# Four chained attention layers: the narrow value products of a job on four column groups, the column bias through a product of diagonals, and the order of the fills moved

### What does this kernel compute?

```python
def _L0_xattn_ref(x, cond, wq, wk, wv, wo, norm_w):          # and L3
    xn = rmsnorm(x, norm_w)
    q = (xn @ wq).reshape(B, T, N_HEADS, HEAD_DIM)
    k = (cond @ wk).reshape(B, S, N_KV_HEADS, HEAD_DIM)
    v = (cond @ wv).reshape(B, S, N_KV_HEADS, HEAD_DIM)
    qg = q.reshape(B, T, N_KV_HEADS, n_rep, HEAD_DIM)
    scores = jnp.einsum('btgrd,bsgd->bgrts', qg, k) * scale
    attn = jax.nn.softmax(scores.astype(jnp.float32), axis=-1).astype(q.dtype)
    out = jnp.einsum('bgrts,bsgd->btgrd', attn, v).reshape(B, T, N_HEADS * HEAD_DIM)
    return residual + out @ wo

def _L1_xattn_ref(hidden_states, encoder_hidden_states, mask_A, mask_B, Wq, Wk, Wv, Wo, bo,
                  token_indices_A, token_indices_B):          # and L2
    ...
    logits = jnp.einsum('bhqd,bhkd->bhqk', q, k) * scale
    col_bias = jnp.zeros((HW, T), logits.dtype)
    col_bias = col_bias.at[:, token_indices_A].set((-SUPPRESS * suppress_A_in)[:, None])
    col_bias = col_bias.at[:, token_indices_B].set((-SUPPRESS * suppress_B_in)[:, None])
    probs = jax.nn.softmax(logits + col_bias[None, None, :, :], axis=-1)
    out = jnp.einsum('bhqk,bhkd->bhqd', probs, v)
    ...
    return out @ Wo + bo + residual
```

### What does the change do?

The value products of a narrow job are no longer made half by half, on two column groups each: both halves' products are made together when the second half's turn comes, on four column groups. The copies of the transposes get a buffer for each half. The column bias is made from four diagonals (the identity times a per-partition hit) and one product with the matrix of 1/128, which runs as a fill named "bias"; the large compare and reduction go, and with them the wait of the loads of contexts 2 and 3 (and so of all loads behind them). A narrow job's bias is a broadcast zero. The split of weight piece 0 stands behind the first maxima, those of pieces 6 and 7 one turn later. In the last eight halves ACT makes the second transposed copy, between its two groups of exponentials. ACT rounds context 1 in place of POOL; the narrow keys are held in kn_lo in place of kn_raw. The table of fills is moved, mostly to later turns.

```diff
 FILLS = {
     -1: ["kn0.0"],
-    0: ["vn0", "k0.0"], 1: ["kn1.0", "k0.1", "k0.2"], 2: ["k0.3", "v0.0"], 3: ["v0.1", "v0.2", "vn1"],
-    4: ["v0.3", "k1.0"], 5: ["k1.1", "k1.2"], 6: ["k1.3", "v1.0"], 7: ["v1.1", "v1.2"],
-    8: ["v1.3", "k2.0"], 9: ["k2.1"], 10: ["k2.2", "kn0.3"], 11: ["k2.3", "vn2"], 12: ["v2.0"], 13: ["v2.1"],
-    14: ["v2.2", "k3.0"], 15: ["v2.3"], 16: ["k3.1"], 17: ["k3.2"], 18: ["k3.3"], 19: ["v3.0"], 20: ["v3.1"],
-    21: ["v3.2"], 22: ["v3.3", "kn1.3"],
-    24: ["k4.0"], 25: ["k4.1", "kn2.0"], 26: ["k4.2", "vn3"], 27: ["k4.3", "v4.0"], 28: ["v4.1"], 29: ["v4.2", "kn3.0", "v4.3"],
-    30: ["k5.0"], 31: ["k5.1", "k5.2"], 32: ["k5.3"], 33: ["v5.0", "v5.1"], 34: ["v5.2"], 35: ["v5.3", "k6.0"],
-    36: ["k6.1"], 37: ["k6.2", "k6.3"], 38: ["v6.0", "v6.1"], 39: ["v6.2", "v6.3"],
-    44: ["kn2.3"], 45: ["k7.0"], 46: ["k7.1"], 47: ["k7.2"], 48: ["k7.3"], 50: ["v7.0"], 51: ["v7.1"],
-    52: ["v7.2"], 53: ["v7.3", "kn3.3"],
+    0: ["vn0"], 1: ["k0.0", "kn1.0"], 2: ["k0.1", "k0.2"], 3: ["k0.3", "v0.0"], 4: ["vn1", "v0.1"],
+    5: ["v0.2", "bias"], 6: ["v0.3", "k1.0"], 7: ["k1.1", "k1.2"],
+    8: ["k1.3"], 9: ["v1.0"], 10: ["v1.1", "kn0.3"], 11: ["v1.2", "vn2"], 12: ["v1.3", "k2.0"], 13: ["k2.1"],
+    14: ["k2.2"], 15: ["k2.3", "v2.0"], 16: ["v2.1", "k3.0"], 17: ["k3.1"], 18: ["v2.2", "k3.2"], 19: ["v2.3"],
+    20: ["k3.3"], 21: ["v3.0"], 22: ["v3.1"], 23: ["v3.2", "kn1.3"],
+    24: ["v3.3"], 25: ["k4.0", "kn2.0"], 26: ["k4.1", "vn3"], 27: ["k4.2"], 28: ["k4.3"], 29: ["v4.0", "kn3.0"],
+    30: ["v4.1", "v4.2"], 31: ["v4.3"], 32: ["k5.0", "k5.1"], 33: ["k5.2"], 34: ["k5.3", "v5.0"], 35: ["v5.1"],
+    36: ["v5.2", "v5.3"], 37: ["k6.0"], 38: ["k6.1", "k6.2"], 39: ["k6.3", "v6.0"],
+    41: ["v6.1"], 43: ["kn2.3", "v6.2"], 44: ["v6.3"], 45: ["k7.0"], 46: ["k7.1"], 47: ["k7.2"], 48: ["k7.3"],
+    50: ["v7.0"], 53: ["v7.1", "kn3.3"], 55: ["v7.2"], 57: ["v7.3"],
 }
...
-        probsT = sb("probsT", [P, 2, BANK])
+        probsT = sb("probsT", [P, 2, 2, BANK])
...
+        def late_copy(o):
+
+            return valid(o) and o >= 2 * NJOBS - 8
...
             piece(5)
-            sp.wait_ge(bias_made, 1)
             context(2)
             context(3)
...
-                pool.wait_ge(c_loaded[p], 16)
-                nc.gpsimd.tensor_copy(c_hi[:, p], c_in[p]).then_inc(rest_rounded, 1)
+                if p > 1:
+                    pool.wait_ge(c_loaded[p], 16)
+                    nc.gpsimd.tensor_copy(c_hi[:, p], c_in[p]).then_inc(rest_rounded, 1)
                 pool.wait_ge(rest_rounded, p)
                 nc.gpsimd.tensor_tensor(c_lo[:, p], c_in[p], c_hi[:, p].bitcast(F32),
                                         ALU.subtract).then_inc(rest_split, 1)
...
-                    if i > 1:
-                        act.wait_ge(kn_split, i)
-                    nc.scalar.activation(kn_raw[:], source[:, 0:PAIR], ACT.Copy).then_inc(fill_read[bank], 1)
+                    if i >= 2:
+                        before = KN_ORDER[i - 2]
+                        last = max(n for n, (l, b) in enumerate(JOBS) if f"kn{b // 2}.{l}" == before)
+                        act.wait_ge(kd_made, 2 * narrow_index(last) + 2)
+                    nc.scalar.activation(kn_lo[:, i % 2], source[:, 0:PAIR], ACT.Copy).then_inc(fill_read[bank], 1)
...
                 for name in FILLS.get(o - 1, [])[1:]:
-                    fill_out(name)
+                    if name != "bias":
+                        fill_out(name)
                 if valid(o):
                     exponentials(o, 0)
+                if late_copy(o - 2):
+                    act.wait_ge(pt_full[1], o - 1)
+                    nc.scalar.activation(probsT[:, o % 2, 1, :], pt_ps[1][:], ACT.Copy).then_inc(pt_read[1], 1)
+                if valid(o):
                     exponentials(o, 1)
...
+            act.wait_ge(c_loaded[1], 16)
+            nc.scalar.activation(c_hi[:, 1], c_in[1], ACT.Copy).then_inc(rest_rounded, 1)
...
             def match_tokens():
 
-                dve.wait_ge(keys_made, 1)
                 dve.wait_ge(tokens_loaded, 16)
-                setup(nc.vector.tensor_copy(key_f, key_i[:]))
                 setup(nc.vector.tensor_copy(tok_f[:, :, 0:2], tok_i[:]))
 
                 setup(nc.vector.tensor_scalar(tok_f[:, :, 2:4], tok_f[:, :, 0:2], float(S), None, ALU.add))
-                shape = [P, LAYER_MASKS, S, 4]
-                setup(nc.vector.tensor_tensor(equal, key_f.unsqueeze(1).unsqueeze(3).broadcast_to(shape),
-                                              tok_f[:].unsqueeze(2).broadcast_to(shape), ALU.is_equal))
+                setup(nc.vector.tensor_scalar(tok_f[:], tok_f[:], key_index, None, ALU.is_equal))
+                setup(nc.vector.tensor_reduce(hits[:].rearrange("p l m -> p (l m)"), tok_f[:], mybir.AxisListType.X, ALU.max))
+                setup(nc.vector.tensor_scalar(only_a[:], hits[:, :, 1], -1.0, 1.0, ALU.mult, ALU.add))
+                setup(nc.vector.tensor_tensor(only_a[:], only_a[:], hits[:, :, 0], ALU.mult))
+                for j in range(4):
+                    on = hits[:, j, 1:2] if j < 2 else only_a[:, j - 2:j - 1]
+                    nc.vector.tensor_scalar(diagonals[:, j, :], identity, on, None, ALU.mult).then_inc(diagonals_made, 1)
 
             def column_bias():
 
-                setup(nc.vector.tensor_reduce(hits, equal, mybir.AxisListType.X, ALU.max))
-                of_mask = hits.rearrange("p (l m) s -> p m l s", m=2)
-                setup(nc.vector.tensor_scalar(suppress[:], mask, -SUPPRESS, SUPPRESS, ALU.mult, ALU.add))
-                setup(nc.vector.tensor_scalar(free, of_mask[:, 1], -1.0, 1.0, ALU.mult, ALU.add))
-                setup(nc.vector.tensor_tensor(free, free, of_mask[:, 0], ALU.mult))
-                setup(nc.vector.tensor_scalar(col_bias[:, 0:2, :], of_mask[:, 1], suppress[:, 1:2], None, ALU.mult))
+                bank = fill_bank("bias")
+                setup(nc.vector.tensor_scalar(suppress[:], mask, -SUPPRESS * C, SUPPRESS * C, ALU.mult, ALU.add))
+                dve.wait_ge(fill_full[bank], fill_count("bias"))
+                columns = fill_ps[bank][:].rearrange("p (j s) -> p j s", j=4)
+                setup(nc.vector.tensor_scalar(col_bias[:], columns[:, 0:2], suppress[:, 1:2], None, ALU.mult))
                 setup(nc.vector.scalar_tensor_tensor(
-                    out=col_bias[:, 0:2, :], in0=free, scalar=suppress[:, 0:1], in1=col_bias[:, 0:2, :],
+                    out=col_bias[:], in0=columns[:, 2:4], scalar=suppress[:, 0:1], in1=col_bias[:],
                     op0=ALU.mult, op1=ALU.add))
+                dve.sem_inc(fill_read[bank], 1)
                 dve.sem_inc(bias_made, 1)
...
-                bias = col_bias[:, 2 if l in NARROW else l - 1, :]
+                bias = no_bias[:].broadcast_to([P, S]) if l in NARROW else col_bias[:, l - 1, :]
...
-                nc.vector.tensor_copy(probsT[:, side, :], pt_ps[side][:]).then_inc(pt_read[side], 1)
+                nc.vector.tensor_copy(probsT[:, o % 2, side, :], pt_ps[side][:]).then_inc(pt_read[side], 1)
...
                     transposes_out(o - 2, 0)
-                    transposes_out(o - 2, 1)
+                    if not late_copy(o - 2):
+                        transposes_out(o - 2, 1)
+                if o == 0:
+                    split_piece(0)
                 if valid(o):
                     inverse_sums(o, 0)
                 if o in (0, 1, 2):
                     split_piece(o + 1)
                 if o == 3:
                     match_tokens()
-                if o == 4:
+                if o == 5:
                     column_bias()
-                if o in (5, 6):
-                    split_piece(o + 1)
-
-            nc.vector.memset(col_bias[:, 2, :], 0.0)
+                if o in (6, 7):
+                    split_piece(o)
...
-            split_piece(0)
...
+                elif name == "bias":
+                    pe.wait_ge(diagonals_made, 4)
+                    last = nc.tensor.matmul(out[:], mean_w[:], diagonals.rearrange("p j s -> p (j s)"), start=True, stop=True)
...
             def weighted_values(n, h):
                 o = 2 * n + h
                 l, b = job(n)
-                if n > 0 and (h == 0 or l not in NARROW):
+                if l in NARROW and h == 0:
+                    return
+                if n > 0:
                     pe.wait_ge(v_read, uses(n, h) - 1)
-                if h == 0 and n > 0:
+                if n > 0 and (h == 0 or l in NARROW):
                     pe.wait_ge(y_read, n)
                 for side in range(2):
                     pe.wait_ge(pt_read[side], o + 1)
...
                     i = narrow_index(n)
                     pe.wait_ge(vn_made, i + 1)
                     for r in range(REP):
-                        for side in range(2):
-                            rows = slice(32 * (2 * h + side), 32 * (2 * h + side) + 32)
+                        for g in range(KV_HEADS):
```

(48 more changed lines are left out.)

### Where does the old version spend its time?

How to read it: one execution, slowest core, us unless ns; L and a number is a source line. 1 busy time by engine, 2 the same in 40 slices (tenths; PEclk the granted TensorE clock), 3 DMA queues, 4 the chain that set the end, 5 groups by cost and what they waited for, 6 DMA issues and landing times.

```text
span 408.1 us, 10552 instructions
## 1 busy us (share of the span) xinstructions
PE 380.6 (93%) x3552; PEld 331.2 (81%) x3552; DVE 278.2 (68%) x1430; ACT 265.8 (65%) x1143; POOL 206.7 (51%) x238
## 2 busy tenths in 40 slices
PE   7999596999999999989999999999999999987775
PEld 6877495899899988968868878888999898866564
DVE  3769955456555756578668877668757756688983
ACT  4585657586657657557477777688777656655870
POOL 5766643254323334468476676345333334567841
PEclk9599898999999999999999999999999999999989
DMA  8700150000000000000000000000000000000000
GB/s 257 323 2 2 45 214 1 2 2 2 2 0 2 2 2 2 2 2 0 2 9 7 8 9 3 0 2 2 2 2 2 2 2 2 0 2 3 6 8 13
DMA packets 4739, 9.71 MB, mean 24 GB/s; under 512 B 592, under 2 KB 3152, under 8 KB 4432
## 3 DMA queue, kind: packets, MB, share of 16 engines
q1 hardware_dynamic: 4400, 8.72, 5.9%
q10 hardware_dynamic: 288, 0.33, 0.3%
HBM read 8.53 MB, written 0.52 MB: 22 GB/s over the span
## 4 chain that ended last, share of the span: by engine, by line
PE 81%; DVE 11%; issue 3%; ACT 3%; DMA 1%; SPq 0%; DVEq 0%
PE pt_ps L791 13%; PE scores_ps L778 9%; PE v_ps L840 8%; PE fill_ps L656 8%; PE fill_ps L658 8%; PE fill_ps L657 8%; PE q_ps L745 7%; PE v_ps L810 7%; PE v_ps L822 7%; PE scores_ps L765 6%; DVE probs L577 6%; ACT probs L462 2%; DVE probsT L588 2%; DVE oT L595 1%; DMA smalls<-in_small 1%
## 5 line engine op out<-in xcount | busy, mean ns | idle before, releaser
L462 ACT ACTIVATE probs<-probs,negmax 128x128 f32<-128x128 f32 x512 | 198.4, 389 | 114.3 <-DVE negmax L577 114.3
L356 POOL TENSOR_TENSOR probs<-probs,inv 128x512 f32<-128x512 f32 x128 | 134.8, 1054 | 186.0 <-DVE inv L584 185.1
L462 ACT ACTIVATION_READ_ACCUMULATOR probs<-probs,negmax 128x1 f32 x512 | 95.6, 187 | 0.0
L577 DVE CUSTOM_DVE_ANT_0 probs<-scores_ps,col_bias,inv_rms 128x128 f32<-128x128 f32 x256 | 73.5, 346 | 21.3 <-PE scores_ps L765 21.1
L577 DVE CUSTOM_DVE_ANT_0 probs<-scores_ps,col_bias 128x128 f32<-128x128 f32 x256 | 58.2, 284 | 41.9 <-PE scores_ps L778 41.9
L588 DVE COPY probsT<-pt_ps 128x512 f32<-128x512 f32 x128 | 82.3, 684 | 5.4 <-PE pt_ps L791 3.4
L791 PE MATMUL pt_ps<-smalls,probs 128*128 128x128 f32 x512 | 72.2, 286 | 0.0
L791 PEld LDWEIGHTS pt_ps<-smalls,probs 128*128 128x128 f32 x512 | 57.0, 145 | 12.6 <-issue 11.3
L810 PE MATMUL v_ps<-probsT,v_narrow 128*32 128x128 f32 x512 | 36.2, 286 | 11.9 <-issue 8.2
L810 PEld LDWEIGHTS v_ps<-probsT,v_narrow 128*32 128x32 f32 x512 | 27.2, 113 | 21.8 <-issue 16.4
L577 DVE DVE_READ_ACCUMULATOR2_ANT negmax<- 128x1 f32 x512 | 43.4, 85 | 0.0
(11 more groups left out here) (90 smaller groups left out, 582.5 us busy)
## 6 DMA issues: line engine op xcount, KB each, us to landing
kT<-in_kv_w SPq DMA_DIRECT2D x6, 512.0 KB, 6.9
w_qo<-in_qo_w SPq DMA_DIRECT2D x2, 1024.0 KB, 9.8
v<-in_ctxT SPq DMA_DIRECT2D x4, 256.0 KB, 3.8
v<-in_kv_w SPq DMA_DIRECT2D x2, 512.0 KB, 11.1
outT<-x SPq DMA_DIRECT2D x8, 64.0 KB, 1.6
x<-in_xT SPq DMA_DIRECT2D x1, 384.0 KB, 8.2
oT<-in_narrow_kv ACTq DMA_DIRECT2D x1, 320.0 KB, 3.0
wn<-in_narrow_w SPq DMA_DIRECT2D x2, 128.0 KB, 4.9
```

The costliest lines, as they stand in the source:

```text
L356: nc.gpsimd.tensor_tensor(p4, p4, inv[:, o % 2, side, :].unsqueeze(2).broadcast_to([P, 4, S]), ALU.mult,).then_inc(probs_made[side], 1)
L462: last = nc.scalar.activation(e, e, ACT.Exp, scale=-1.0, bias=negmax[:, o % 2, side, q:q + 1], accum_out=rowsum[:, o % 2, side, q:q + 1])
L577: last = nc.vector.tensor_tensor_reduce(out=probs[:, o % PROBS_RING, side, cols], in0=scores_ps[side][:, cols], in1=bias, scale=scale, sca ...
```

### How fast was the old version?

| | |
|---|---|
| time, median of 3 runs | 409.97 us (409.69 to 411.9) |
| profiled execution, its own time | 409.9 us |
| its span in the profile | 408.1 us |
| mean granted clock of TensorE | 0.973 of full speed |
| PE busy | 380.6 us (93%) |
| DVE, ACT, POOL busy | 278.2, 265.8, 206.7 us |
| chain that ended last | PE 81%, DVE 11%, issue 3%, ACT 3% |
| narrow value products (line 810), PE busy | 36.2 us, 512 instructions |
| wide value products (line 822), PE busy | 35.0 us, 512 instructions |
| transposed copies on DVE (line 588) | 82.3 us, 128 of 684 ns |
| maxima on DVE (line 577), narrow and wide | 73.5 and 58.2 us |

### What happened to the run time?

Change in run time: -4.5%.

The changed kernel took 392.24 us (median of four runs, 389.08 to 392.45) against 410.08 us before; the ratio is 0.9547, with a 95% interval of 0.9494 to 0.9600. A fourth run of the kernel before, 410.19 us, has moved its median from 409.97 to 410.08 us. A run that took over 1.5% longer than the fastest of its kernel, at a lower clock, is in no median or ratio. Stages are read from one profiled run of each kernel.

A forecast was written before the change was run, and what follows sets the result against it. PE was taken as the limit over most of the span. Gains of 6.5 (middle), 2.5 (early jobs), 7 (bias, loads) and 2.5 us (tail) sum to 18.5; less 3.5 held back, 410 us becomes 395, range 387 to 402.

The forecast's parts named there:

- the first jobs: Before 80 us: 7 us kept of 11 us of idle PE and low clock, plus about 2.5 us from four narrow jobs.
- the middle: Eight narrow jobs where PE is busy 99.14 of 100 us: joint value products give about 6.5 us.
- the tail: From 380 to 390 us, DVE busy 9.80 of 10 us: eight transposed copies go to ACT, giving about 2.5 us.
- 3.5 us held back: Whole kernel: 3.5 us taken off the 18.5 us sum for waits newly made by joint products and moved fills.
- the bias and the loads: From 40 to 80 us: diagonals replace compare and reduce, context loads no longer wait; 7 of 11 us counted as kept.
- the four early jobs' products: Four early narrow jobs: value products made together on four column groups give about 2.5 us.
- The first standstill: PE's 4.21 us standstill between 40 and 80 us, said to end when DVE has made the bias and reached the maxima.
- The product of a job: A narrow job's 32 value product instructions on four column groups: 1.34 us taken, 0.8 us off a job.
- 32 weight loads: In a narrow job's joint products: weight loads, 0.80 us for 16, may not shrink and would hold it at 1.60 us.
- a stall of 0.7 us a job: Slower case: products behind both halves' copies stall PE 0.7 us in each of 16 jobs; about 412 us, slower 0.02.
- The moved fills: Fills move later; with the joint products they may make new waits, for which 3.5 us together is held back.

### Why was the prediction right, and which of its terms were not?

The time of 395 us, with a range of 387 to 402, held (392.24 measured). The prediction had named the right causes for the first jobs, but the nearness of the total is in good part luck: the first jobs gave 6.5 us more than forecast, the middle 5 us less and the tail 4 to 5 us less, an unforecast 2.7 us came from fills moved between them, and 3.5 us held back were not needed.

**Main cause of the outcome: the first jobs run without PE standing still.** The output of the twelfth job comes 17.4 us earlier with one fill of 1.4 us still to be done, so the early stage gave 16.0 of the 17.8 us. From 40 to 80 us PE was idle for 7.3 us before and 0.5 us after, and its mean clock rose from 0.91 to 1.00. The 7.3 us were two standstills, 4.21 and 3.10 us. Both ended 0.1 us after DVE had added a job's output to x and so freed the tile of the next value products. DVE had come to it late: the first time because of the bias, the second because it had waited 4.30 and 2.04 us for weight pieces whose loads were issued only after the bias. Several parts share the gain. With the value products alone put back on two column groups, the twelfth job came 6.0 us later; with the old bias alone put back, 5.6 us later; with nothing but the loads' wait for the bias put back, 6.7 us later, 398.5 us in all. In that last run the later loads alone made PE stand still for 4.07 us. The new bias alone in the kernel before gave 4.9 us early and 404.2 us in all, against 408.8 us; up to 2.1 us are missing there, since DVE read the bias a turn later than in the changed kernel and PE waited for that. The 4.9 us and the 6.0 us leave about 5 of the 16 us. Those 2.1 us may be part of it, and so may the clock of the start: its mean from 10 to 30 us was 0.54 and 0.95 before, 0.66 and 1.00 after, which is worth 1.7 us by an estimate from these four rows. The rest falls to the fills moved out of the first turns and to the reordered splits of weights and context. These were not run by themselves, so that share is what is left over, not shown.

**The prediction gave the early stage 7 us for the bias and the loads and 2.5 us for the four early jobs' products.** The sum of 9.5 us was short of 16.0. The two causes were named rightly: the bias work on DVE, and late loads that make engines wait in order. The first standstill was said to end when DVE goes on to its maxima; it ended a step before, with the addition of a job's output. The size of the bias term was good (5 to 7 us measured, 7 forecast). The products' term was too small: four jobs at the forecast 0.8 us are already 3.2 us, they save 4.3 us of PE time, and 6.0 us were found. What the prediction left out is that the joint products put PE's wait for a job's output one turn later; with two column groups put back, PE stood still at that wait for 1.26 us again.

**The product of a job was put at 1.34 us; it takes 1.08 us.** The prediction feared that 32 weight loads would need 1.60 us; they take 0.81 us, where 16 took 0.80. Four column groups overlap fully, loads and products alike: 32 instructions in the time in which the whole array passes 8 (1.05 us). By the Trainium skill, "TensorEngine Tiling (Array Packing)", section "Theoretical Speedup", a dimension of at most 32 allows up to four times; this trace agrees, with 3.9. The prediction also feared a stall of 0.7 us a job behind the copies of both halves: PE's idle time just before the joint products is 7.4 us in 16 jobs, against 11.9 us before the old ones.

**The middle was to give 6.5 us and gave 1.2 to 1.5: the step that failed.** It was argued from a PE that was busy 99.14 of 100 us. The eight jobs there do save 8.6 us of PE time, but PE is then busy only 93.17 of 100 us, and 99.16 again when the products alone are put back. What failed is the step from PE's busy share to PE as the only limit. A second limit lay close behind: DVE works through maxima, narrow queries and copies in order, and PE now waits for them (waits of PE in the narrow jobs of the middle: us in total, times, longest):

```profile
PE v_ps L832 <- DVE probsT L603: 3.5, 6, 0.6
PE scores_ps L785 <- DVE qn_lo L575: 3.4, 5, 0.7
```

Where half of the transposed copies of these jobs went from DVE to ACT, the first of these waits was gone, the same jobs came 3.8 us earlier and PE was busy 96.68 of 100 us. So DVE's queue was the limit. The Trainium skill says in "TensorEngine Tiling (Array Packing)", section "PSUM Bottleneck", that after the array is packed the copies out of PSUM may become the limit, and to use both ScalarE and VectorE for them; this case agrees, with those 3.8 us.

**The tail was to give 2.5 us and lost 2.2.** The last four jobs take 32.6 us instead of 30.5. The prediction reckoned with DVE, the busiest engine there, and put the clock and the joint products of these four jobs at nothing. The joint products now wait for the last of the copies, which ACT makes between two groups of exponentials, and the clock has fallen:

```profile
378.38 0.57 ACT L485 ACTIVATE probsT<-pt_ps 128x512 f32<-128x512 f32 x1
...
379.20 1.94 PE L832 MATMUL v_ps<-probsT,v_narrow 128*32 128x128 f32 x32 [2.60 <-ACT probsT L485]
```

PE waits 2.60 us, then needs 1.94 us for the 32 instructions that took 1.08 us at full clock. The larger part of the loss is the clock. Three other kernels ran the same code in the last four jobs (the old bias put back, the loads' wait put back, the last fills put back); with clocks of 0.83 to 1.00 in the windows in which the changed kernel shows 0.67 to 0.73 they took 29.6, 29.9 and 29.6 us. That is 3 us less than 32.6, and their four longest waits of PE are as long as in the changed kernel (2.1, 2.1, 2.6 and 0.9 us). The run of the changed kernel itself that had a mean clock of 0.982 was 3.2 us shorter than the three at 0.967. With the value products back on two groups the clock stayed full and these jobs took 28.4 us. So of the 4.2 us between 32.6 and 28.4 about 3 go with the low clock, and the joint products' waits and the rest of the clock share about 1.2.

PE was busy only 2.92 of the 5 us before 360 us, with a wait of 2.08 us for DVE's queries, and its clock fell after that; with two groups the same wait is 1.07 us long and the clock stayed. But in the kernel before, too, PE was busy only 3.26 of the 5 us before 360 us, and the clock stayed at 1.00 to 380 us. So why the clock falls in one run and not in another stays open. What the copies on ACT are worth is not settled either: without them the last four jobs took 0.2 us longer, at other clocks, and with them but on two groups 2.1 us less than before the change, at a clock of 1.00 where the kernel before had 0.85 to 1.00.

**The moved fills were to cost part of 3.5 us held back.** Near the end they gained instead: the two fills taken out of turns 51 and 52 brought job 24 forward by 2.8 us, and were made in turns in which PE had idle time; when both kernels had made all fills, the gain was 4.0 us. With them put back, the kernel took 396.1 us. Of the fills moved in the first turns no run shows the price.

### What carries over to other kernels?

A PE that is busy 99% of a stage shows only that nothing else is slower, not by how much. Before PE time is counted as time, look at the next queue in the loop: here DVE allowed 1.5 of 8.6 us, and moving its copies allowed 3.8 more. Price a wait in an early stage with all that stands behind it in order, loads too, and expect several parts to share one standstill: each part alone was worth 5 to 7 us of 16, and the bias work and the loads' wait did not add. Where PE already waits, as at this tail, time saved on it can be lost again to a lower clock, so such a stage is compared over several runs.

### What did the runs show of the hardware?

Four column groups of 32 take their weights and pass their products fully side by side in float32: 32 loads in 0.81 us and 32 products in 1.08 us, against 0.80 and 1.07 us for 16 on two groups. At the tail one code ran at unlike clocks: its last four jobs took 32.6 us where the windows show a clock of 0.67 to 0.73, and 29.6 to 29.9 us in three kernels that show 0.83 to 1.00 there. With 1.07 us of PE work a job put back, the mean clock of the whole run was 0.986 to 0.991 in four runs of four, against 0.967 in three and 0.982 in one; that this work is what keeps the clock up is likely, not shown. Everywhere between job 3 and job 27 stretches of four or more jobs with the same code agreed within 0.03 us between kernels.
